# Preparation of an attention and expert block: ScalarE normalises, modulates by feature columns and makes the bf16 parts; keys are written straight into place; weights are turned behind the first projection

## The edit

Weights and the turned table get a place of their own, which later becomes that of `kall`. Only the first four weights are turned ahead of batch 0; the other nine groups follow its first projection. The shift and scale of the modulation are kept as feature columns (`modc`), the gains alone as rows. ScalarE normalises with a scale and bias per row, modulates while it moves the turned rows out of PSUM, and makes the first and second bf16 part; VectorE keeps the rotation, the two subtractions and the product. The parts of the keys are written into `kall` directly (batches in reverse order), without `ks_d`. In the dense stage the second modulation moves from VectorE to ScalarE in the same way. The diff, cut to its core:

```diff
+        early = ExitStack()
+        wnat = sb("wnat", [P, 24 + NCH, D], at=early)
+        dT = sb("dT", [P, NCH, D], at=early)
+        early.close()
         kall = sb("kall", [P, B, G2, S], BF16, at=att)
...
-        stage = sb("stage", [P, 5, S], at=prep)
-        wnat = stage[:, :, :].rearrange("p f (t d) -> p (f t) d", d=D)
+        stage = sb("stage", [P, 7, S], at=prep)
...
-        over = ExitStack()
-        dT = sb("dT", [P, NCH, D], at=over)
-        over.close()
+        rests = (stage[:, 5, :], stage[:, 6, :])
...
+
+            def ones_of_keys(bs):
+                for hh in range(2):
+                    sp.dma_start(kall[64 * hh + KR:64 * hh + HALF, bs, :, :].rearrange("p b g n -> p (b g) n"),
+                                 onesk[:, :].unsqueeze(1).broadcast_to([HALF - KR, (bs.stop - bs.start) * G2, S])).then_inc(s["k1_ld"], 16)
+            ones_of_keys(slice(2, 4))
...
             for b in range(B):
-                for qk, dst, order in ((0, qs_d, (0, 0, 1, 1, 0, 2)), (1, ks_d, (0, 1, 0, 1, 2, 0))):
+                if b == 2:
+                    sp.wait_ge(s["wt_sb"], (24 + NCH) // 4)
+                    sp.dma_start(dT_d, dT[:, :, :]).then_inc(s["dT_st"], 16)
+                    ones_of_keys(slice(0, 1))
+                    sp.wait_ge(s["dT_st"], 16)
+                    ones_of_keys(slice(1, 2))
+                for qk, order in ((0, (0, 0, 1, 1, 0, 2)), (1, (0, 1, 0, 1, 2, 0))):
                     sp.wait_ge(s["parts"], 2 * b + qk + 1)
                     for hh in range(2):
                         for r, part in enumerate(order):
-                            sp.dma_start(dst[b, hh, r * HD:(r + 1) * HD, :, :].rearrange("d g s -> (d g) s"),
-                                         qkp[64 * hh:64 * hh + 64, qk, part, :]).then_inc(s[parts_st[qk][b // 2]], 16)
+                            own = qkp[64 * hh:64 * hh + 64, qk, part, :]
+                            if qk == 0:
+                                sp.dma_start(qs_d[b, hh, r * HD:(r + 1) * HD, :, :].rearrange("d g s -> (d g) s"), own).then_inc(s[parts_st[0][b // 2]], 16)
+                            else:
+                                sp.dma_start(kall[64 * hh + r * HD:64 * hh + (r + 1) * HD, own_keys(b), :, :], own).then_inc(s[k_in[b // 2]], 16)
                     if (b, qk) == (2, 0):
                         sp.wait_ge(s["c_ready"], 5)
                         load_pair(0)
             load_pair(1)
-            for b in range(B):
-                for hh in range(2):
-                    sp.dma_start(kall[64 * hh:64 * hh + KR, b, :, P:S], ks_d[b, hh, :, :, P:S]).then_inc(s["kb_ld"], 16)
...
+            def normalise(b):
+                a.wait_ge(s["shift_ready"], b + 1)
+                if b:
+
+                    a.wait_ge(s["hT_ps"], b)
+                for t in range(NI):
+                    last = nc.scalar.activation(hn[:, t, :], xin[:, b, t, :], ACT.Identity, bias=shift[:, t:t + 1], scale=rs[:, t:t + 1])
+                last.then_inc(s["h_ready"], 1)
+
             def turned(b):
                 a.wait_ge(s["hT_ps"], b + 1)
-                nc.scalar.activation(hT[:, :], pb[0][:, :], ACT.Copy).then_inc(s["hT_sb"], 1)
+                if b == 0:
+                    a.wait_ge(s["modc_sb"], 1)
+                nc.scalar.activation(hT[:, :], pb[0][:, :], ACT.Identity, bias=modc[:, 0, b:b + 1], scale=modc[:, 1, b:b + 1]).then_inc(s["hT_sb"], 1)
+
+            def high_part(u):
+                b, qk = u // 2, u % 2
+                a.wait_ge(s["res_ready"], u + 1)
+                if b:
+
+                    a.wait_ge(s[parts_st[qk][(b - 1) // 2]], 16 * 12 * (1 + (b - 1) % 2))
+                nc.scalar.activation(qkp[:, qk, 0, :], (qf, kf)[qk], ACT.Copy).then_inc(s["hi_ready"], 1)
+
+            def middle_part(u):
+                a.wait_ge(s["rest_ready"], u + 1)
+                nc.scalar.activation(qkp[:, u % 2, 1, :], rests[u % 2], ACT.Copy).then_inc(s["mid_ready"], 1)
...
             weights_turned(0)
-            for b in range(B):
-                a.wait_ge(s["mod_ps"], b + 1)
-                nc.scalar.activation(mod[:, b, :, :].rearrange("p m d -> p (m d)"), pb[b][:, 0:768], ACT.Copy).then_inc(s["mod_sb"], 1)
+            a.wait_ge(s["mod_ps"], 1)
+            nc.scalar.activation(mod[:, :, :, :].rearrange("p b m d -> p (b m d)"), pb[1][:, :], ACT.Copy).then_inc(s["mod_sb"], 1)
             deviations(0)
-            a.wait_ge(s["w_in"], 16 * setup_in["w_in"])
+            normalise(0)
+            turned(0)
             for n in range(1, (24 + NCH) // 4):
                 weights_turned(n)
             a.wait_ge(s["c_ready"], 5)
-            turned(0)
             for b in range(B):
+                high_part(2 * b)
+                if b:
+                    middle_part(2 * b - 1)
+                values(b)
                 if b + 1 < B:
                     deviations(b + 1)
-                values(b)
+                    normalise(b + 1)
+                high_part(2 * b + 1)
                 if b + 1 < B:
                     turned(b + 1)
+                middle_part(2 * b)
                 diagonal_logits(b)
+            middle_part(2 * B - 1)
...
-                nc.scalar.activation(h2T[:, :, :].rearrange("p b n -> p (b n)"), pb[0][:, 0:512], ACT.Copy).then_inc(s["h2T_sb"], 1)
+                for b in range(B):
+                    last = nc.scalar.activation(h2T[:, b, :], pb[0][:, b * P:(b + 1) * P], ACT.Identity, bias=modc[:, 2, b:b + 1], scale=modc[:, 3, b:b + 1])
+                last.then_inc(s["h2T_sb"], 1)
...
             turn_weights(0)
+            pe.wait_ge(s["silu_c"], 1)
+            for k, m in enumerate((0, 1, 3, 4)):
+                last = mm(pb[2][:, 4 * k:4 * k + B], wm[:, m * D:(m + 1) * D], sc[:, :], start=True, stop=True)
+            last.then_inc(s["modc_ps"], 1)
             pe.wait_ge(s["scb"], 1)
...
+            gains = wm.rearrange("p (m d) -> p m d", d=D)
             for b in range(B):
-                mm(pb[b][:, 0:512], scb[:, b, :], wm[:, 0:512], start=True, stop=True)
-                mm(pb[b][:, 512:768], scb[:, b, :], wm[:, 512:768], start=True, stop=True).then_inc(s["mod_ps"], 1)
-            pe.wait_ge(s["w_in"], 16 * setup_in["w_in"])
-            for n in range(1, (24 + NCH) // 4):
-                if n < 4:
-                    pe.wait_ge(s["mod_sb"], n + 1)
-                else:
-                    pe.wait_ge(s["wt_sb"], n - 3)
-                turn_weights(n)
-            pe.wait_ge(s["c_ready"], 5)
+                for k, m in enumerate((2, 5)):
+                    last = mm(pb[1][:, (2 * b + k) * D:(2 * b + k + 1) * D], scb[:, b, :], gains[:, m, :], start=True, stop=True)
+            last.then_inc(s["mod_ps"], 1)
...
                 pe.wait_ge(s["h_ready"], b + 1)
+                if b == 1:
+                    pe.wait_ge(s["wt_sb"], (24 + NCH) // 4)
                 if b >= 2:
...
                 else:
-                    pe.wait_ge(s["bcol_sb"], 1)
+                    pe.wait_ge(s["wt_sb"], (24 + NCH) // 4)
...
             turn(0)
             project(0, 0)
+            pe.wait_ge(s["w_in"], 16 * setup_in["w_in"])
+            for n in range(1, (24 + NCH) // 4):
+                if n == 2:
+                    pe.wait_ge(s["hT_sb"], 1)
+                elif n >= 4:
+                    pe.wait_ge(s["wt_sb"], n - 3)
+                turn_weights(n)
             for b in range(B):
                 values(b)
                 project(b, 1)
...
                     if s_ == 0:
-                        pe.wait_ge(s["k1_ld"], 32)
+                        pe.wait_ge(s["k1_ld"], 96)
                     if s_ < 2:
-                        pe.wait_ge(s[ka_ld[s_]], 16 * 4)
-                    if s_ == 2:
-                        pe.wait_ge(s["kb_ld"], 16 * 2 * B)
+                        pe.wait_ge(s[k_in[s_]], 16 * 24)
...
                         place = to[:, hh * 512 + m * w:hh * 512 + (m + 1) * w]
-                        last = mm(place, qa[64 * hh:64 * hh + HALF, par, bb, g0 + m, :], kall[64 * hh:64 * hh + HALF, batch(s_, bb), g0 + m, c0:c0 + w],
+                        last = mm(place, qa[64 * hh:64 * hh + HALF, par, bb, g0 + m, :], kall[64 * hh:64 * hh + HALF, own_keys(batch(s_, bb)), g0 + m, c0:c0 + w],
                                   start=m == 0, stop=not last_block, skip_group_check=True)
...
-            def normalise(b):
+            def scales(b):
                 v.wait_ge(s["sd_ready"], b + 1)
                 lk(V.reciprocal(rs[:, :], sd[:, :]))
-                if b:
-
-                    v.wait_ge(s["hT_ps"], b)
-                for t in range(NI):
-                    after(V.tensor_scalar(hn[:, t, :], xin[:, b, t, :], mv[:, t, 0:1], rs[:, t:t + 1], ALU.subtract, ALU.mult))
-                settled()
-                lk(V.tensor_tensor(hn[:, :, :], hn[:, :, :], mod[:, b, 1:2, :].broadcast_to([P, NI, D]), ALU.mult))
```

(173 more changed lines are left out.)

4 lines of the change are left out of this document (removed).

## What the kernel has to compute

```python
mod = (_silu(L0_c) @ L0_wmod).reshape(4, 6, 1, 128)
sa, ca, ga, sb, cb, gb = (mod[:, k] for k in range(6))
ga = (2 * (ga >= 0) - 1) * jnp.maximum(jnp.abs(ga), 0.25)     # gb likewise
h = _layernorm(x) * (1 + ca) + sa
qkv = h @ Wqkv.T + bqkv                       # 16 heads of 8 features
q_rot, k_rot = (r * cos + _rotate_half(r) * sin for r in (q_rot, k_rot))
probs = softmax(q @ k.T * scale + causal_mask)
L = eye(s) - tril(probs, -1)
A = solve_triangular(L, diagonal(probs) * v, lower=True)
x = x + ga * (A @ Wd.T + bd)
h = _layernorm(x) * (1 + cb) + sb
x = x + gb * (gated_mlp(h) + experts_of_top_8(h))
```

## Where the time went without the edit

| what | us |
|---|---|
| median of 3 runs (lowest to highest) | 1965.62 (1962.29 to 1968.4) |
| profiled execution, its own time | 1966.87 |
| span of the profiled execution | 1965.1 |
| TensorE matmul busy | 1492.7 (76%) |
| VectorE busy | 1541.4 (78%) |
| ScalarE busy | 571.5 (29%) |
| GpSimd busy | 85.3 (4%) |
| chain that ended last, by engine | VectorE 46%, TensorE 40%, issue 5%, ScalarE 5% |

### One profiled run, no edit

How to read it: one execution, slowest core, us unless ns; L and a number is a source line. 1 busy time by engine, 2 the same in 40 slices (tenths; PEclk the granted TensorE clock), 3 DMA queues, 4 the chain that set the end, 5 groups by cost and what they waited for, 6 DMA issues and landing times.

```text
span 1965.1 us, 50053 instructions
## 1 busy us (share of the span) xinstructions
PE 1492.7 (76%) x21984; PEld 997.5 (51%) x21984; DVE 1541.4 (78%) x3723; ACT 571.5 (29%) x810; POOL 85.3 (4%) x89
## 2 busy tenths in 40 slices
PE   6665378887867768888987875678888787878876
PEld 4343255554545445544544543446556464646546
DVE  4983678888787697789788555688898989898896
ACT  2001122322433243334444452232231313232230
POOL 1000000000000000000000000000000000000000
PEclk8776666666887686677677685789898898989898
DMA  8469532220232022032021122000000000000000
GB/s 194 97 150 175 104 64 63 64 64 10 64 63 56 17 56 56 15 59 56 11 55 39 18 56 87 2 1 7 1 7 2 6 2 6 2 6 7 2 6 7
DMA packets 131421, 86.14 MB, mean 44 GB/s; under 512 B 100738, under 2 KB 118276, under 8 KB 126724
## 3 DMA queue, kind: packets, MB, share of 16 engines
q1 hardware_dynamic: 131204, 82.95, 19.3%
HBM read 31.54 MB, written 49.28 MB: 41 GB/s over the span
## 4 chain that ended last, share of the span: by engine, by line
DVE 46%; PE 40%; issue 5%; ACT 5%; POOL 1%; DMA 1%; SPq 1%; DVEq 0%; POOLq 0%; ACTq 0%
DVE mraw L1249 12%; DVE tb L1290 7%; DVE zb L1295 6%; PE pb L1013 5%; PE pb L928 4%; PE pb L908 3%; PE pb L938 3%; DVE iv L1357 3%; PE pb L1027 3%; PE pb L1038 3%; DVE sv L1350 3%; PE pb L871 2%; DVE r L1433 2%; PE pb L854 2%; DVE su L1444 2%
## 5 line engine op out<-in xcount | busy, mean ns | idle before, releaser
L1249 DVE TENSOR_REDUCE mraw<-pb 128x2 f32<-128x1024 f32 (+3 forms) x304 | 350.4, 1163 | 70.6 <-PE pb L859 53.1
L629 ACT ACTIVATE et<-pb 128x1024 f32<-128x1024 f32 x224 | 229.5, 1024 | 235.5 <-PE pb L871 234.8
L1290 DVE TENSOR_TENSOR tb<-cst,zb 128x31 f32<-128x31 f32 (+15 forms) x496 | 178.2, 359 | 71.7 <-POOL cst L554 59.2
L854 PE MATMUL pb<-kall,qa 64*128 64x512 bf16 (+3 forms) x768 | 148.5, 425 | 73.0 <-DVE mraw L1249 67.2
L908 PE MATMUL pb<-et,a_all 128*9 128x128 f32 x3584 | 179.9, 331 | 2.0 <-issue 1.1
L1295 DVE TENSOR_TENSOR zb<-zb,tb 128x31 f32<-128x31 f32 (+15 forms) x496 | 169.0, 341 | 13.4
L1027 PE MATMUL pb<-r,hoty 128*128 128x64 bf16 x3072 | 122.9, 207 | 72.3 <-DVE r L1433 58.6
L871 PE MATMUL pb<-qm,kall 64*128 64x128 bf16 x2304 | 140.6, 255 | 29.8 <-ACT et L629 13.2
L1027 PEld LDWEIGHTS pb<-r,hoty 128*128 128x128 bf16 x3072 | 117.0, 107 | 83.5 <-DVE r L1433 60.7
L1013 PE MATMUL pb<-h2T,down_s 128*128 128x512 f32 x256 | 132.0, 669 | 33.8 <-ACT su L704 33.8
L871 PEld LDWEIGHTS pb<-qm,kall 64*128 64x128 bf16 x2304 | 83.8, 109 | 93.3 <-issue 35.6
(11 more groups left out here) (190 smaller groups left out, 2178.9 us busy)
## 6 DMA issues: line engine op xcount, KB each, us to landing
ed_d<-ed SPq DMA_DIRECT2D x32, 1024.0 KB, 4.5
cst<-ed_d SPq DMA_DIRECT2D x128, 64.0 KB, 4.8
qs_d<-qkp SPq DMA_DIRECT2D x48, 128.0 KB, 2.4
ks_d<-qkp SPq DMA_DIRECT2D x48, 128.0 KB, 2.4
qa<-qs_d SPq DMA_DIRECT2D x64, 96.0 KB, 2.6
kall<-ks_d SPq DMA_DIRECT2D x8, 672.0 KB, 21.6
xin<-L_attn_hidden_states SPq DMA_DIRECT2D x4, 512.0 KB, 9.2
kall<-onesk SPq DMA_DIRECT2D x2, 1024.0 KB, 18.6
```

What stands on the lines that cost most here:

```text
L629: nc.scalar.activation(dst, src, ACT.Exp, scale=SCALE).then_inc(s["exp_done"], 1)
L854: last = mm(place, qa[64 * hh:64 * hh + HALF, par, bb, g0 + m, :], kall[64 * hh:64 * hh + HALF, batch(s_, bb), g0 + m, c0:c0 + w], start=m ...
L1249: V.reduce_max(mraw[:, bb, :, g0:g0 + count, c0 // 512], unit_bank(k)[:, :].rearrange("p (e n) -> p e n", e=2)[:, :, 0:count * w].rearrang ...
L1290: V.tensor_tensor(tb[:, 0:u, 0:w], xb[:, par, j:j + 1, u:].broadcast_to([P, u, w]), zb[:, par, 0:u, j:j + 1].broadcast_to([P, u, w]), ALU. ...
```

## Timing with the edit

The kernel now needs 2.2% more time.

The changed kernel takes 2007.91 us (four runs, 2000.77 to 2014.95) against 1965.23 for the kernel before in the same measurement: ratio 1.0219, 95% interval 1.018 to 1.0258. It is about 43 us slower.

What follows compares the result with a forecast made beforehand. One chain, VectorE feeding TensorE batch by batch, was taken to bound the kernel where the change acts. Gains of 15 + 7 + 18 less 3 made 37 us: 1965.6 - 37 = about 1928 us, range 1908 to 1945.

Steps and rivals of the forecast that it cites:

- Faster by 37 us, 1928: Whole kernel: 37 us off 1965.6, to about 1928 us; chance of faster 0.94.
- The head: Before the first key projection: no wait for the turned table's store, start at about 44 instead of 59.18, 15 us gained.
- The loop: Batch loop before attention: period falls from 25.6 to 23 us per batch, 2.5 gained three times, about 7 us.
- The trip of the first diagonal blocks: Pause at 181.28: the loads into the keys' tile vanish, about 8 of 26.09 us of waiting stay, 18 gained.
- The table's store and the ones inside the loop: Turned table's store and half of the ones, now inside the batch loop: perhaps 3 us lost.
- Nothing in the dense stage: Dense stage: the chain runs through TensorE where the modulation stood, so no gain or loss was counted.
- The way to slower: Batch loop: slowly draining key parts hold ScalarE, about 40 us per batch, costing 43, ending near 1972; chance of slower 0.03.

## Looking back

### Why the prediction was wrong

The main cause of the 2.2% is the slow landing of the key stores, in an order of work that waits for it. Key parts written straight into their SBUF tile, 8 partitions at a time, land 19.9 to 20.0 us behind the last issue, where stores to DRAM took 2.4. And the new order puts that landing on the path: ScalarE makes the next high part in the place that those stores still read, and behind it in its list are the turned rows of the batch after, which TensorE needs. It stood 73.2 us for these stores, in three waits. With the keys sent by way of DRAM and the rest changed, the ratio to the kernel before was 1.002; with direct writes alone in the old order, 1.0007; with both, 1.0219. With both, but the landing cut to 2.44 us by spreading the same bytes over 48 target partitions, it was 0.9935.

- **Faster by 37 us, 1928.** The kernel was about 43 us slower: 2007.91 against 1965.23. Attention began at 198.91 instead of 149.97, 48.9 us later, where the forecast had it near 128; a new wait for query loads added 17.3, and a shorter pause gave back 21.5.
- **The head, 15 us gained.** The key projection of batch 0 did start 13.5 us earlier (45.64 against 59.18). But the path goes on through the key parts, and the new order finishes the last part of the keys behind the next batch's query projection. The first key store was issued at 70.7 us, before at 72.2: of 15 us there remained 1.5.
- **The loop, 23 us per batch, 7 gained.** This is the step that failed. The 23 us added ScalarE's passes and TensorE's projections but put at nothing the round trip of the stores through the single place for the parts, which both orders wait for. The old one has work to do meanwhile: with direct writes that landed 19.1 us behind the last issue it waited 17.6 us for them in all. The new one does not, it waited 73.2, and query and key stores take turns in it. The period was 44.4 us; with keys by way of DRAM, where landing is 2.4 us, still 26.4, no better than the 25.6 of before.
- **The trip of the first diagonal blocks, 18 gained.** Right in kind and nearly in size: the pause fell from 26.09 to 4.57, by 21.5, and with the reload put back it was 29.31 again. But most of it went to a new wait, 17.17 us for query loads behind the last key stores.
- **The table's store and the ones inside the loop, 3 lost.** About right: the period that holds them was 47.9 us against 44.4, 3.5 more; with keys by way of DRAM 32.4 against 26.4, 6.0 more.
- **Nothing in the dense stage.** Right within about 2 us: the difference is 44.7 us at the end of the first inverse, 42.5 at the first product with the turned rows of the dense stage (1210.6 to 1253.1) and 44.7 at the end.
- **The way to slower.** Key parts draining slowly into few partitions, with ScalarE waiting for the place, was named, with 40 us per batch and 1972. It was what happened, with 44.4 us per batch. By its own terms the sum was about 1979 and not 1972: 40 us per batch stand in place of the 7 gained in the loop and not beside them. It also kept the 15 us of the head and had no wait for the query loads. At 3 chances in 100 it was weighed wrongly: no row told how fast such a store lands, and the kernel before had none.

Two runs bear on where the forecast gain went. With the landing spread to 48 target partitions (keys out of order, same bytes), the kernel took 1953.09 against 1967.05. With two places for the key parts and the slow stores kept, it took 1988.12 against 1968.96: the wait for the keys' place was gone, but what stood in the queue behind the key stores came late: query stores landed 13.00 and 15.94 us behind their last issue, and the turned table's store took 21.78 us, where with the keys by way of DRAM it took 4.43. So the slow stores cost more than the one wait that the trace names: 2.8% between 0.9935 and 1.0219, of which the second place took back 1.5.

Left open: how the slowness divides between the number of target partitions and the number of DMA engines that serve them. Between 8 and 16 targets both doubled, or nearly (51.2% and 90.1% of the 16 engines' time was taken). The engines alone are not the limit: with 48 targets 49.8% of their time moved 144 GB/s, with 8 targets 51.2% moved 59. A DRAM target described by 8 was to tell the two apart and did not confine the transfers.

### What to carry to other kernels

When a store's source is reused, the store's landing belongs to the loop: before moving work to another engine, list what that engine does between issue and reuse, because two harmless parts (a slower store, a list with less to do meanwhile) can multiply. When a transfer gets a new target, price it by a row with the same kind of target, not by the same bytes to another place. A removed reload is worth its pause only if what replaces it doesn't hold up the loads behind it.

### What the runs showed of the hardware

The rate of a store from SBUF into SBUF went with the number of target partitions. The same 12 x 128 KB (1.573 MB) took 27.3 us from first issue to landing with 8 target partitions (70.75 to 98.01), 15.9 us with 16 (72.7 to 88.59) and, as 16 transfers, 11.9 us with 48 (68.6 to 80.51), there held by the issuing at about 0.6 us each: 58, 99 and 132 GB/s. The twelve stores into 8 partitions each stood in the queue together and went to different groups of partitions; 58 GB/s is what they made in sum. With 48 targets the sources were 48 partitions too, otherwise 64. The DMA view of a stretch in which only key stores moved, changed kernel (79 to 97 us; the last number is the share of 16 engines' time):

```profile
DMA packets 592, 1.07 MB, mean 59 GB/s; under 512 B 72, under 2 KB 72, under 8 KB 592
...
q1 hardware_dynamic: 592, 1.07, 51.2%
```

with 16 targets (80 to 88 us):

```profile
DMA packets 474, 0.76 MB, mean 95 GB/s; under 512 B 104, under 2 KB 104, under 8 KB 474
...
q1 hardware_dynamic: 474, 0.76, 90.1%
```

and with 48 (69 to 79 us):

```profile
DMA packets 928, 1.44 MB, mean 144 GB/s; under 512 B 225, under 2 KB 225, under 8 KB 928
...
q1 hardware_dynamic: 928, 1.44, 49.8%
```

With 8 targets half of the engines' time is taken, with 16 nearly all of it, at little more than one and a half times the rate; with 48 again half, at more than twice the rate of 8. An estimate from these rows, share times 16 engines times the stretch by the number of packets: a packet kept its engine for about 0.25 us with 8 targets, 0.24 with 16 and 0.09 with 48. The Trainium skill, page "SBUF — State Buffer", section "Door 1: The DMA port swizzle", says that a transfer's bandwidth goes with how many of 16 ports its partitions reach, at about 27 GB/s each, and gives four ports for partitions 0 to 15. By its mapping 8 such partitions reach two, an estimate of 54 GB/s, and 16 reach four, 109 GB/s: the 58 and 99 measured here are of that size, the one a little above, the other a little below. The Trainium skill, page "DMA: Bandwidth & Descriptors", section "Why a DMA increments its semaphore by 16 and not by 1", says that the number of engines is the largest up to 16 that divides the outermost counts of both sides. By it 8 targets get eight engines and 16 get sixteen; the shares of 51.2% and 90.1% agree.
